# Second layer norm's statistics moved from VectorE to GpSimd, with the rotation of q and k moved to a later step

## The diff under test

`statistics()` now serves both norms. For the second it reads XR, writes the centred values to XN2, and runs its eight parts in the steps of the new list `MIDDLE` (22 to 33), with `inverse_root(1)` in step 34 (before: 27). `normalise(1)` then only multiplies, in steps 35 to 38 (before: it subtracted the mean and multiplied in steps 33 to 36). `rope()` of the next batch goes from step 29 to step 39. VectorE no longer calls `gather_stats(1, ...)` in steps 21 to 24; for the last batch, whose second norm comes after the attention, it still does.

```diff
+    MIDDLE = (22, 24, 25, 26, 29, 30, 32, 33)
...
-            def statistics(b, part):
+            def statistics(n, b, part):
+                src, to = (XA, XA) if n == 0 else (XR, XN2)
...
+                def centre(half):
+                    for quarter in (2 * half, 2 * half + 1):
+                        c = slice(2 * quarter, 2 * quarter + 2)
+                        own.inc(nc.gpsimd.tensor_tensor(to[:, c, :], src[:, c, :],
+                                                        average[:, c].unsqueeze(2).to_broadcast([P, 2, H]), ALU.subtract))
...
                 if part == 0:
-                    pool.wait_ge(rope_done, 2 * ROPE_TILES * max(b, 1))
-                    pool.wait_ge(xa_in, 16 * (b + 1))
-                    own.inc(nc.gpsimd.tensor_tensor(by_tile, XA[:, :, 0:H // 2], XA[:, :, H // 2:H], ALU.add))
+                    if n == 0:
+                        pool.wait_ge(rope_done, 2 * ROPE_TILES * max(b, 1))
+                        pool.wait_ge(xa_in, 16 * (b + 1))
+                    else:
+                        pool.wait_ge(x1_ready, TT * (b + 1))
+                        pool.wait_ge(xn2_out, 16 * b)
+                    own.inc(nc.gpsimd.tensor_tensor(by_tile, src[:, :, 0:H // 2], src[:, :, H // 2:H], ALU.add))
...
                 elif part == 3:
                     own.wait(pool)
-                    for quarter in range(2):
...
+                    centre(0)
                 elif part == 4 or part == 6:
                     own.wait(pool)
-                    own.inc(nc.gpsimd.tensor_tensor(by_half, XA[:, i, :], XA[:, i, :], ALU.mult))
+                    own.inc(nc.gpsimd.tensor_tensor(by_half, to[:, i, :], to[:, i, :], ALU.mult))
                     if part == 4:
-                        for quarter in range(2, 4):
...
+                        centre(1)
                 else:
                     fold(by_half, H, 1, deviation[:, i].unsqueeze(2))
...
-            def normalise(n, b, out, src, ready, quarter):
+            def normalise(n, b, out, ready, quarter):
...
-                if n:
-                    own.inc(nc.gpsimd.tensor_tensor(out[:, i, :], src[:, i, :], mean[n][:, i].to_broadcast(shape),
-                                                    ALU.subtract))
-                    own.wait(pool)
...
-                if b and S == 27:
-                    inverse_root(1, b)
+                if b and S in MIDDLE:
+                    statistics(1, b - 1, MIDDLE.index(S))
+                if b and S == MIDDLE[-1] + 1:
+                    inverse_root(1)
...
-                if more and S == 29:
-                    rope(b + 1)
-                if b and 33 <= S <= 36:
-                    normalise(1, b, XN2, XR, xn2_ready, S - 33)
+                if b and 35 <= S <= 38:
+                    normalise(1, b, XN2, xn2_ready, S - 35)
+                if more and S == 39:
+                    rope(b + 1)
...
-                if prev and 21 <= S <= 24:
-                    if S == 21 and b > 1:
-                        for h in range(2):
-                            dve.wait_ge(xn2_ready[h], 2 * (b - 1))
-                    dve.wait_ge(x1_ready, TT * (b - 1) + 2 * (S - 20))
-                    gather_stats(1, XR, S - 21)
...
-            dve.wait_ge(stats_ready[1], TT // 2 * B)
+            dve.wait_ge(stats_ready[1], TT // 2)
```

More of the change, by code:

```diff
@@ L452, in statistics, with inverse_root @@
                     own.wait(pool)
-                    for quarter in range(2):
-                        c = slice(2 * quarter, 2 * quarter + 2)
-                        own.inc(nc.gpsimd.tensor_tensor(XA[:, c, :], XA[:, c, :], average[:, c].unsqueeze(2).to_broadcast([P, 2, H]),
-                                                        ALU.subtract))
+                    centre(0)
                 elif part == 4 or part == 6:
                     own.wait(pool)
-                    own.inc(nc.gpsimd.tensor_tensor(by_half, XA[:, i, :], XA[:, i, :], ALU.mult))
+                    own.inc(nc.gpsimd.tensor_tensor(by_half, to[:, i, :], to[:, i, :], ALU.mult))
                     if part == 4:
-                        for quarter in range(2, 4):
-                            c = slice(2 * quarter, 2 * quarter + 2)
-                            own.inc(nc.gpsimd.tensor_tensor(XA[:, c, :], XA[:, c, :],
-                                                            average[:, c].unsqueeze(2).to_broadcast([P, 2, H]), ALU.subtract))
+                        centre(1)
                 else:
                     fold(by_half, H, 1, deviation[:, i].unsqueeze(2))
-            def inverse_root(n, count):
+            def inverse_root(n):
                 y = rstd[n]
-                if n:
-                    pool.wait_ge(stats_ready[n], TT // 2 * count)
-                else:
-                    own.wait(pool)
-                own.inc(nc.gpsimd.tensor_scalar(spread[:], squares[n] if n else deviation[:], 1.0 / H, EPS, ALU.mult, ALU.add))
+                own.wait(pool)
+                own.inc(nc.gpsimd.tensor_scalar(spread[:], deviation[:], 1.0 / H, EPS, ALU.mult, ALU.add))
                 own.wait(pool)
@@ L540, in _ @@
                 if b == 0 and S in EARLY:
-                    statistics(1, EARLY.index(S))
+                    statistics(0, 1, EARLY.index(S))
                 if b == 0 and S == EARLY[-1] + 1:
-                    inverse_root(0, 1)
+                    inverse_root(0)
                 if b + 2 < B and S in LATE:
-                    statistics(b + 2, LATE.index(S))
+                    statistics(0, b + 2, LATE.index(S))
                 if b + 2 < B and S == LATE[-1] + 1:
-                    inverse_root(0, b + 2)
-                if b and S == 27:
-                    inverse_root(1, b)
+                    inverse_root(0)
+                if b and S in MIDDLE:
+                    statistics(1, b - 1, MIDDLE.index(S))
+                if b and S == MIDDLE[-1] + 1:
+                    inverse_root(1)
                 if more and 13 <= S <= 16:
-                    normalise(0, b + 2, XA, XA, xn_ready, S - 13)
-                if more and S == 29:
+                    normalise(0, b + 2, XA, xn_ready, S - 13)
+                if b and 35 <= S <= 38:
+                    normalise(1, b, XN2, xn2_ready, S - 35)
+                if more and S == 39:
                     rope(b + 1)
-                if b and 33 <= S <= 36:
-                    normalise(1, b, XN2, XR, xn2_ready, S - 33)
                 if b and 47 <= S <= 50:
```

## What the kernel has to compute

```python
x = x + attention(layernorm(x))          # rotation of q and k on the last 256 tokens, softmax over 1024 keys
n = layernorm(x)                         # the second norm: mean and variance over the 256 features
scores = softmax(n @ gate_w.T)           # each expert takes its 128 best tokens of a sequence
x = x + experts(n, scores) + shared(n)
```

## Where the time went without the edit

| | |
|---|---|
| median of 3 runs | 2351.36 us (2350.05 to 2356.03) |
| profiled execution | 2354.57 us, span 2352.2 us |
| busy TensorE, VectorE, ScalarE, GpSimd | 93%, 79%, 66%, 45% |
| maxima on VectorE (L604) | 2048 tiles, 683 ns each |
| statistics of the second norm on VectorE (L570), 800 to 1300 us | 12 instructions, 705 ns each |
| exponentials on ScalarE (L718) | 2048 tiles, 610 ns each |
| GpSimd, 800 to 1300 us: bias of q (L412), split's subtraction (L405), XN2 subtraction (L493) and multiplication (L496) | 729, 1268, 1041 and 1039 ns each |
| GpSimd, one inverse_root(), from 839.33 us to 842.40 us | 3.1 us |
| GpSimd, one split_maxima(), from 864.92 us to 866.42 us | 1.5 us |

### Its profile

One profiled execution on the slowest core, in us unless ns is written; L12 is line 12 of the kernel. 1 busy time (PEld: TensorE's weight loads), 2 busy tenths in 40 slices (PEclk: granted clock), 3 DMA queues, 4 the chain that ended last, 5 costly groups with the idle time before them and its releaser, 6 DMA issues. The chain is left out here.

```text
span 2352.2 us, 42150 instructions
## 1 busy us (share of the span) xinstructions
PE 2186.0 (93%) x15502; PEld 1270.0 (54%) x15502; DVE 1848.3 (79%) x3103; ACT 1557.9 (66%) x3056; POOL 1051.3 (45%) x1561
## 2 busy tenths in 40 slices
PE   4899999999999999999999997899979999999996
PEld 3233333334333333343333224788868888888986
DVE  4899999999999999999999993566654555555553
ACT  2489999999998998998998895333323334334332
POOL 4442555564465456456451220000004666666664
PEclk8699999999999999999999998899999999999998
DMA  4002013112122122122122012432313444544543
GB/s 114 5 26 35 17 41 71 35 45 67 35 67 65 33 61 53 35 61 51 35 59 46 24 44 74 135 107 81 106 61 101 105 101 107 109 96 109 112 91 36
DMA packets 204835, 156.19 MB, mean 66 GB/s; under 512 B 110080, under 2 KB 185728, under 8 KB 204672
## 3 DMA queue, kind: packets, MB, share of 16 engines
q1 hardware_dynamic: 180096, 120.47, 18.3%
q0 software_dynamic: 24576, 33.57, 8.3%
HBM read 78.50 MB, written 50.33 MB: 55 GB/s over the span
## 5 line engine op out<-in xcount | busy, mean ns | idle before, releaser
L604 DVE TENSOR_REDUCE sb_MX<-ring 128x1 f32<-128x512 f32 x2048 | 1281.7, 683 | 65.6 <-PE ring L874 41.9
L718 ACT ACTIVATE sb_PR<-rot 128x512 f32<-128x512 f32 x2048 | 1118.3, 610 | 124.0 <-PE rot L885 108.7
L874 PE MATMUL ring<-sb_KT,sb_QT 32*128 32x512 bf16 x2048 | 503.7, 391 | 76.4 <-DVE sb_MX L604 63.0
L896 PE MATMUL pv<-sb_PR,sb_VA 128*32 128x512 f32 x4096 | 548.0, 607 | 2.6 <-ACT sb_OT L770 0.6
L874 PEld LDWEIGHTS ring<-sb_KT,sb_QT 32*128 32x128 bf16 x2048 | 122.0, 91 | 674.1 <-DVE sb_MX L604 620.6
L885 PE MATMUL rot<-sb_QT,sb_KT 32*128 32x512 bf16 x2048 | 405.7, 386 | 0.9
L1194 ACT ACTIVATE ex_GL<-ex_gu 128x512 f32<-128x512 f32 x128 | 76.5, 598 | 348.6 <-PE ex_gu L63 346.4
L1261 DVE TENSOR_TENSOR ex_HF<-ex_GL,ex_gu 128x512 f32<-128x512 f32 x128 | 87.5, 683 | 252.1 <-ACT ex_GL L1194 252.1
L1109 POOL TENSOR_TENSOR ex_pool_scratch<-identity 128x1 f32<-128x1 f32 x96 | 35.4, 369 | 461.4 <-POOLq L951 316.6
L1152 POOL DMA_INDIRECT out<-ex_YS,ex_rows_out x128 | 209.9, 1640 | 43.6 <-issue 43.1
L61 PE MATMUL ex_gu<-ex_XH,weights_high 128*128 128x512 f32 x512 | 201.0, 393 | 2.4 <-DVE ex_XL L1253 2.4
(11 more groups left out here) (170 smaller groups left out, 4108.3 us busy)
## 6 DMA issues: line engine op xcount, KB each, us to landing
sb_XA<-x SPq DMA_DIRECT2D x8, 1024.0 KB, 5.4
sb_XR<-x SPq DMA_DIRECT2D x8, 1024.0 KB, 5.3
out<-sb_XR SPq DMA_DIRECT2D x8, 1024.0 KB, 4.5
xn<-sb_XN SPq DMA_DIRECT2D x8, 1024.0 KB, 4.6
xn2T<-sb_XT SPq DMA_DIRECT2D x8, 1024.0 KB, 4.2
sh_XG<-xn2T SPq DMA_DIRECT2D x16, 512.0 KB, 5.4
sh_X<-out SPq DMA_DIRECT2D x16, 512.0 KB, 4.8
weights<-WgT SPq DMA_DIRECT2D x16, 512.0 KB, 4.2
```

The costliest lines, as they stand in the source:

```text
L604: nc.vector.reduce_max(MX[:, unit % 2, half, j, qt % 4:qt % 4 + 1], ring[m % RING][:], AX.X).then_inc(ring_done, 1)
L718: out = nc.scalar.activation(PR[V % P_STEPS][:, j, :], R[:], ACT.Exp, scale=0.25)
L874: nc.tensor.matmul(ring[m % RING][:], QT[g][r, P * qt:P * qt + P], KT[g][r, 512 * half:512 * half + 512], start=True, stop=True, tile_posi ...
L896: out = nc.tensor.matmul(pv_bank[head(j), :], VA[b % 2][:, kt, 4 * g + j, :], PR[V % P_STEPS][:, j, :], start=(kt == 0), stop=(kt == TT - 1))
```

## Forecast, written ahead of the run

The prediction took attention's three busy engines to go in step, with VectorE's statistics on the path. 14 us saved against 19 us lost waiting for XN2 made 5 us slower: 2356 us, range 2342 to 2366.

## On the chip

The edit cost 1.1% of the run time.

The changed kernel takes 2378.99 us (median of 4 runs, 2378.31 to 2379.66) against 2350.70 us before (4 runs beside it, 2348.56 to 2356.03). The ratio is 1.0112, with a 95% interval of 1.0098 to 1.0126.

What follows compares the result with a forecast made beforehand.

Steps and rivals of the forecast that it cites:

- the price of that wait: Attention, step 37: about 3.2 us of TensorE's standstill reach VectorE in each of six batches, 19 us lost.
- the last batch: Attention's last batch: its GpSimd has no q biases, so the late XN2 should lose nothing there.
- the saving: Attention, VectorE's statistics removed: 1.9 us in each of six batches and 2.4 us in the last, 14 us.
- The wait: Step 37: GpSimd finishes XN2's first half late, at about 867.4 us, so TensorE stands for some 3.6 us.
- the later rotation of q and k: rope() moved to step 39: costs nothing, since its results are needed from step 45 on.
- The rival: Step 37: nothing waits there, the whole saving of 14 us stays, 2337 us; chance of faster 0.17.

## Looking back

### Why the prediction was wrong

It forecast a small loss, 5 us, with 2366 us as its upper bound; the kernel takes 2378.99 us, a loss of 28 us. The main cause is the one that it had named and placed: GpSimd's longer chain makes XN2 late for TensorE's transposition in step 37, and TensorE, working in order, stands for 3.62 us in each of six batches and holds up the maxima. With those transpositions two steps later and all else as changed, the kernel took 2344.65 us, 34 us less than the changed kernel and 0.33% less than before the change; the same move in the kernel before was worth nothing (ratio 0.9993, 0.9983 to 1.0002). Three terms around that cause were mis-sized, and all in the same direction: the price of that wait (19 us forecast, 29.1 in the traces), the last batch (0 and 4.0) and the saving (14 and 7.7). The price of the wait is the step that failed most.

- The wait, forecast as 3.6 us in each of six batches from the durations of GpSimd's parts: right. The trace shows TensorE idle for 3.62 us, released by the multiplication that writes XN2.
- The price of that wait, forecast as 3.2 us per batch because a few score tiles are in hand: mis-sized, it was 4.80 to 4.93 us. The step left out what the standstill does to TensorE's clock. In the 3.3 us behind it the granted clock was 0.52, against 1.00 as far behind that step's reciprocal in the kernel before, and eight products of pv (the weighting of the values) took 1.80 us for 1.06. With the transpositions two steps later neither the wait nor the half clock was there: the granted clock was 1.00 from 110 to 1400 us. With only the first transposition one step later TensorE waited 1.13 us in six batches of the profiled run: five kept the full clock and lost 0.92 us each, 0.2 less than the wait, and one got the half clock and lost 2.46. So the half clock cost 1.5 us there, and by these sizes the wait of 3.6 us costs 3.6 - 0.2 + 1.5 = 4.9. The 1.5 us rest on one batch, and the sum that they give fits the other six. The Trainium skill ("TensorE: Matmul & The Clock Gate", section "What's actually happening") says that the throttle is the default and activity releases it. The trace of the changed kernel agrees: the clock was 1.00 while TensorE was busy for 10.00 of 10 us, and fell behind the standstill.
- The last batch, forecast to lose nothing since GpSimd has no q biases there: wrong, it lost 3.96 us. The forecast's own terms did not give nothing: 3.6 us less 2.2 for the biases and 0.5 for the q copy leaves 0.9. The steps of that batch are shorter too (20.3 us for eight, where the others take 20.9), so the deadline comes earlier. TensorE waited 1.83 us, and the granted clock was 0.58 in the 6.9 us that followed, which cost more than the 1.5 us above: about 3.96 - (1.83 - 0.2) = 2.3 us by the same sum, an estimate.
- The saving, forecast as 1.9 us in six batches and 2.4 in the last, 14 us: mis-sized, it was 0.96 and 1.89, 7.7 us. In six batches (the interval between VectorE's reciprocals of steps 21 and 29 shows it) a wait of 1.2 us stood behind the statistics that were removed: in step 24 TensorE needs the last piece of XA, transposed in step 23, copied by ScalarE and split by GpSimd. The statistics had hidden most of it, since VectorE was busy meanwhile. With that transposition moved to step 22 as well, the kernel took 2332.58 us, the wait was gone and the interval fell from 22.05 to 20.78 us. The floor could have been read in the trace before: in batch 0, which has no second norm, the same interval was 22.07 us, and with the statistics 23.02. Why the last batch saved 1.89 us and not 2.4 no run tested; its interval fell to 20.26 us, the length of its next one (20.26), which held no statistics.
- With the measured sizes the sum is 6 x 4.86 + 3.96 - 6 x 0.96 - 1.89 = 25.5 us, which is what the trace of attention shows; the medians differ by 28.3, and the 3 us between are of the size by which the expert stage differs from trace to trace (909 to 915 us in six of them).
- That the later rotation of q and k costs nothing: right. With it still in step 39 and the deadline moved, no interval was longer than before by more than 0.04 us.
- The rival, that nothing waits in step 37 and 14 us are gained, fell with the trace, which has the wait of 3.62 us. Nor is GpSimd's load a cost by itself: with 118 us more work on it and the transpositions moved, the kernel was faster than before, and the maxima took 682 ns each, against 683 before. The Trainium skill ("GPSIMD Engine Reference", section "Key points") states that GpSimd shares its SBUF interfaces with VectorE and names VectorE's instructions with two SBUF inputs or in a two-port mode as those that collide. The maxima have one input, in PSUM, and showed no slowing in this trace.

### What to carry to other kernels

When work moves to an engine that is idle half of the time, look for the first consumer of its result and for its deadline: here 49% busy was no room at all between steps 29 and 37, and two steps of postponement in the consumer turned +1.1% into -0.3%. Price a standstill of TensorE at nearly its own length (0.92 of 1.13 us here), plus what the half clock costs where the granted clock falls behind it (1.5 us here). Before counting removed work as saved time, find a stretch of the same trace that lacks it, such as a first or last iteration: it shows the floor below which another wait ends the interval.

### What was not expected of the hardware

TensorE's clock fell after quite short standstills, and not always after the same one: after 1.83 us in the last batch of the changed kernel, and after 1.13 us in one batch of six when the first transposition stood one step later, while in the other five the same 1.13 us left it at 1.00. Nor did length alone decide: the waits of 1.23 and 1.24 us in step 24, seven in the changed kernel and seven with the transpositions two steps later, all left the clock at 1.00. The half clock lasted 3.3 us in batch 4 and most of 6.9 us in the last batch. What decided between equal waits is open; no run here varied it.
